# Two-layer post-norm network: q, k and v projected with stationary weights, their stacks laid out through memory

**Trace summary.** How to read it: one execution, slowest core, us unless ns; L and a number is a source line. 1 busy time by engine, 2 the same in 40 slices (tenths; PEclk the granted TensorE clock), 3 DMA queues, 4 the chain that set the end, 5 groups by cost and what they waited for, 6 DMA issues and landing times.

```text
span 910.4 us, 16051 instructions
## 1 busy us (share of the span) xinstructions
PE 748.3 (82%) x5932; PEld 585.7 (64%) x5932; DVE 666.7 (73%) x1631; ACT 509.2 (56%) x929; POOL 538.0 (59%) x442
## 2 busy tenths in 40 slices
PE   4172677888989898989898989898989897978652
PEld 3151545566868686868686868686767776756442
DVE  3836475878888888888888888888888887756120
ACT  0030352748484848484949494848485756673620
POOL 3605050518585858585858586767676673545654
PEclk9576787999999999999999999999999999999976
DMA  6100304040404040403040403122121203030000
GB/s 192 46 13 0 67 14 82 1 82 2 71 25 71 25 71 25 71 24 71 24 72 24 71 25 68 28 56 40 52 43 46 37 37 47 37 47 1 13 13 12
DMA packets 112062, 39.73 MB, mean 44 GB/s; under 512 B 102440, under 2 KB 105456, under 8 KB 111984
## 3 DMA queue, kind: packets, MB, share of 16 engines
q1 hardware_dynamic: 111984, 38.71, 20.6%
HBM read 21.66 MB, written 16.78 MB: 42 GB/s over the span
## 4 chain that ended last, share of the span: by engine, by line
PE 48%; DVE 26%; ACT 14%; POOL 5%; issue 4%; DMA 2%; SPq 0%; POOLq 0%; ACTq 0%; DVEq 0%
ACT kT L808 6%; PE pA L474 6%; PE pC L682 5%; PE pB L579 5%; PE pC L662 4%; PE pS L601 4%; PE pA L492 4%; ACT qT L808 3%; PE pA L504 3%; DVE nmax L1198 3%; PE pA L460 3%; PE pS L639 3%; PE pO L617 3%; PE pA L518 2%; ACT pt L819 2%
## 5 line engine op out<-in xcount | busy, mean ns | idle before, releaser
L1332 POOL TENSOR_TENSOR rn<-ss,minus_half 128x16 f32<-128x16 f32 x64 | 188.5, 2958 | 70.3 <-DVE ss L1010 70.3
L819 ACT ACTIVATE pt<-pS 128x512 f32<-128x512 f32 x256 | 148.5, 608 | 98.8 <-PE pS L601 98.3
L1198 DVE TENSOR_REDUCE nmax<-pB 128x2 f32<-128x512 f32 x256 | 166.3, 684 | 29.7 <-PE pB L579 29.1
L1383 POOL TENSOR_TENSOR hid_lo<-hr,hid 128x512 fp32r<-128x512 f32 x64 | 90.2, 1409 | 15.3 <-ACT hid L859 15.3
L601 PE MATMUL pS<-qT,kT 98*128 98x256 bf16 x512 | 94.9, 280 | 1.6 <-DMA qT<-nmaxT 1.0
L579 PE MATMUL pB<-kT,qT 96*128 96x256 bf16 x512 | 89.6, 277 | 6.7 <-ACT kT L808 3.9
L1364 POOL TENSOR_TENSOR hsum<-hsum,hsq 128x512 f32<-128x512 f32 x48 | 61.1, 1273 | 48.7 <-ACT hsq L852 48.7
L1359 POOL TENSOR_TENSOR hr<-hr 128x512 f32<-128x512 f32 x64 | 70.7, 1105 | 18.3 <-ACT hr L840 17.6
L662 PE MATMUL pC<-x3T,w1T 128*128 128x256 f32 x256 | 72.7, 314 | 8.1 <-DVE x3T_lo L1257 4.9
L617 PE MATMUL pO<-pt,v_ext 128*32 128x256 f32 x1024 | 68.5, 385 | 4.4 <-ACT pt L819 4.4
L808 ACT COPY qT<-pB 96x1024 bf16<-96x1024 bf16 x64 | 61.5, 1016 | 13.4 <-PE pB L568 13.4
(11 more groups left out here) (182 smaller groups left out, 1955.1 us busy)
## 6 DMA issues: line engine op xcount, KB each, us to landing
qkv_scratch<-qkv SPq DMA_DIRECT2D x16, 768.0 KB, 3.2
pos<-qkv_scratch SPq DMA_DIRECT2D x16, 768.0 KB, 7.0
xa<-in_x SPq DMA_DIRECT2D x16, 256.0 KB, 2.8
out_y<-y SPq DMA_DIRECT2D x16, 256.0 KB, 2.0
pt<-in_wfc SPq DMA_DIRECT2D x1, 1024.0 KB, 6.9
pt<-in_wproj SPq DMA_DIRECT2D x1, 1024.0 KB, 5.0
qkv<-in_const SPq DMA_DIRECT2D x1, 512.0 KB, 3.8
x<-in_qkvT SPq DMA_DIRECT2D x2, 256.0 KB
```

The source lines that it names most:

```text
L819: act.activation(pt[:, (h // 4) % 2, h % 4].rearrange("p s n -> p (s n)"), pS[h % 2][:], ACT.Exp).then_inc(S["probs"], 1)
L1198: dve.tensor_reduce(nmax[:, h * SIDES:(h + 1) * SIDES], pB[h % 2][:].rearrange("p (s k) -> p s k", s=SIDES), AX.X, ALU.max, negate=True).t ...
L1332: pool.tensor_tensor(rn[:].rearrange("p s m -> p (s m)")[:, at], ss[:].rearrange("p s m -> p (s m)")[:, at], minus_half[:, at], ALU.pow).t ...
L1383: pool.tensor_tensor(hid_lo[:, 2 * g:2 * g + 2].rearrange("p c n -> p (c n)"), hr[:, g % 2, :], hid[:, 2 * g:2 * g + 2].rearrange("p c n - ...
```

**Old kernel.**

| what | value |
|---|---|
| time, median of 2 runs | 914.78 us (913.83 to 915.73) |
| profiled execution: its time, its span | 912.22 us, 910.4 us |
| TensorE busy | 748.3 us (82%) |
| VectorE busy | 666.7 us (73%) |
| ScalarE busy | 509.2 us (56%) |
| GpSimd busy | 538.0 us (59%) |
| DMA queue q1 | 111984 packets, 38.71 MB, 20.6% of 16 engines |
| mean granted TensorE clock | 0.930 |

**Task.**

```python
qkv = jnp.einsum('bld,ed->ble', x, W_qkv)
qkv = qkv.reshape(b, 3, H, L, D_H)          # of the flat memory: a head is not a slice of columns
Q, K, V = (qkv[:, 0], qkv[:, 1], qkv[:, 2])
scores = jnp.einsum('bhqd,bhkd->bhqk', Q, K) * D_H ** (-0.5)
attn = jax.nn.softmax(scores, axis=-1)
out = jnp.einsum('bhqk,bhkd->bhqd', attn, V)
```

**Change tried.** The projection is turned around: the weights are stationary, the 256 tokens of a batch move, and the result has features on partitions. ScalarE copies the high bfloat16 part of q and k out of PSUM, VectorE subtracts it (`g_rest`), ScalarE rounds the middle part (`g_mid`), VectorE makes the low part (`g_low`). The three parts go to DRAM (`g_out`), and twelve reads per batch lay them straight into the rows of the stacks (`g_in`); splits, stack transposes and their copies are gone. v goes through DRAM too and is transposed by TensorE (`e_vt`). The attention output is copied out of PSUM by ScalarE instead of VectorE (`e_out_sb`), the factor `HD ** -0.5` moves into the exponential, `v_ext` has one buffer instead of two, the preparation of weights becomes steps of the list (`w_`), and `ORDER` is a new list whose entries can shift a step by turns.

```diff
-LAG = dict(p=0, a=1, g=2, b=3, e=4, c=5)
+LAG = dict(w=0, p=0, a=1, g=2, b=3, e=4, c=5)
...
+    "e_score_10 e_score_11 c_hid_2 e_score_12 e_out_2 e_score_13 e_score_14 b_max_0 b_max_1 g_x2t "
+    "e_score_15 b_max_2 b_max_3 e_out_3 b_max_4 b_max_5 w_turn_0:+1 g_qkv_0 b_max_6 c_hid_3 b_max_7 "
+    "e_outt_0 b_max_8 g_qkv_1 b_max_9 e_outt_1 b_max_10 a_cum b_max_11 g_qkv_2 b_max_12 e_ont b_max_13 "
+    "b_max_14 e_wo a_prt b_max_15 a_attn w_turn_1:+1 e_vt:-1 b_maxt_t c_ms a_xt:-1 w_gate c_y g_x1t:-1 "
+    "a_proj_0:-1 e_score_0:-1 e_score_1:-1 g_gate:-1 c_x3t:-1 e_score_2:-1 e_score_3:-1 a_proj_1:-1 "
+    "e_score_4:-1 c_hid_0:-1 e_out_0:-1 e_score_5:-1 e_score_6:-1 c_hid_1:-1 g_mixt:-1 e_score_7:-1 "
+    "e_score_8:-1 g_mix:-1 e_out_1:-1 e_score_9:-1 "
...
+    "c_store:+2 g_out_0:+1 g_v_out:+1 g_out_1:+1 w_load_proj:+1 b_rows:+1 g_in_0:+1 g_out_2:+1 g_in_1:+1 "
+    "g_in_2:+1 w_load w_load_fc g_v_in:+1 p_load "
...
+            def g_out(i, k, n):
...
+                sp.dma_start(scratch[n].rearrange("(u p n) -> p u n", p=P, n=2 * HD),
+                             flat2(qk_part[n]).rearrange("p (u n) -> p u n", n=2 * HD)).then_inc(S[PART_OUT[n]], 16)
+
+            def g_in(i, k, n):
+
+                sp.wait_ge(S[PART_OUT[n]], nth(i, PER[PART_OUT[n]], 16))
...
+                for w, (dst, parts) in enumerate(((qT[k], Q_PARTS), (kT[k], K_PARTS))):
+                    for r, part in enumerate(parts):
+                        if part == n:
+                            sp.dma_start(dst[r * HD:(r + 1) * HD, :].rearrange("d (h n) -> d h n", h=HEADS),
+                                         scratch[n].rearrange("(w h d n) -> w d h n", w=2, h=HEADS, d=HD)[w]
+                                         ).then_inc(S["qk_in"], 16)
...
             def g_qkv(i, n):
...
-                for s in ((n,) if n < 2 else range(SIDES)):
-                    lo, hi = (0, 512) if n < 2 else (512, 768)
...
-                        ins = three_passes(pA[1][:, at:at + hi - lo], (xgT[:, s, c, :], xgT_lo[:, s, c, :]),
-                                           w_qkv[:, c, lo:hi], w_qkv_lo[:, c, lo:hi],
-                                           first=(c == 0), last=(c == CH - 1))
+                for half in range(2):
+                    cols = slice((2 * n + half) * P, (2 * n + half + 1) * P)
                     for c in range(CH):
+                        passes = ((w_qkv, xgT), (w_qkv_lo, xgT), (w_qkv, xgT_lo))
+                        for q, (w, part) in enumerate(passes):
+                            ins = pe.matmul(pA[1][:, half * T:(half + 1) * T], w[:, c, cols], part[:, c, :],
+                                            start=(c == 0 and q == 0), stop=(c == CH - 1 and q == 2))
...
-            def b_stack(i, g):
...
+            def b_max(i, k, h):
+                if h == 0:
+                    pe.wait_ge(S["qk_in"], nth(i, PER["qk_in"], 192))
...
+            def e_vt(i, k):
+                pe.wait_ge(S["v_in"], nth(i, PER["v_in"], 16))
...
+                        ins = pe.transpose(pO[:, (2 * s + a) * P:(2 * s + a + 1) * P],
+                                           v_heads[:, a, s * P:(s + 1) * P], ident)
...
             def g_qkv_sb(i, n):
...
+                act.copy(every_third(qk_part[0], n, cut), bank[:, :, 0:cut])
...
+            def g_mid(i, k):
...
+                act.copy(flat2(qk_part[1]), flat2(qk_rest)
+                         ).then_inc(S["mid_done"], 1)
...
-            def b_stack_sb(i, k, g):
...
+            def e_out_sb(i, g):
...
+                act.copy(oS[:, g, :].rearrange("p (s t j) -> p s t j", s=SIDES, j=BINS),
+                                pO[:, (g % 2) * T:(g % 2 + 1) * T].rearrange("p (j t s) -> p s t j", s=SIDES, j=BINS)
+                                ).then_inc(S["out_sb"], 1)
...
+            def g_rest(i, n):
...
+                dve.tensor_tensor(every_third(qk_rest, n, cut), pA[1][:].rearrange("p (h n) -> p h n", h=2)[:, :, 0:cut],
+                                  every_third(qk_part[0], n, cut), ALU.subtract).then_inc(S["rest_done"], 1)
+
+            def g_low(i, k):
+                dve.wait_ge(S["mid_done"], nth(i, PER["mid_done"], 1))
+                dve.tensor_tensor(flat2(qk_part[2]), flat2(qk_rest),
+                                  flat2(qk_part[1]), ALU.subtract).then_inc(S["low_done"], 1)
...
-            def b_split_q(i, n):
...
-            def b_split_k(i, n):
...
-            def e_out_sb(i, g):
...
-                dve.tensor_copy(oS[:, g, :], pO[:, (g % 2) * T:(g % 2 + 1) * T]).then_inc(S["out_sb"], 1)
```

More of the change, by code:

```diff
@@ L44 @@
 STACK = PARTS * HD
+ROWS = T
+Q_PARTS = (0, 0, 0, 1, 1, 2)
+K_PARTS = (0, 1, 2, 0, 1, 0)
+PART_OUT = ('hi_out', 'mid_out', 'low_out')
 UNITS = HEADS * SIDES
@@ L208, in mega_kernel @@
         x2 = sb("x2", [P, SIDES, D])
-        qkv = sb("qkv", [P, SIDES, 3 * D])
-        pos = sb("pos", [P, 3, UNITS * HD])
+        qk_part = [sb(f"qk_part{n}", [P, 2 * ROWS, 2], BF16) for n in range(3)]
+        qk_rest = sb("qk_rest", [P, 2 * ROWS, 2])
+        vT = sb("vT", [P, ROWS, 2])
+        v_heads = sb("v_heads", [P, 2, T])
         xb = [sb(f"xb{k}", [P, SIDES, D]) for k in range(2)]
[L214 to L217, removed]
+        prep_in = sb("prep_in", [P, HCH * D])
+        v_ext = sb("v_ext", [P, UNITS, 2 * HD])
         qT = [sb(f"qT{k}", [STACK + 2, UNITS * P], BF16) for k in range(2)]
@@ L301, in apart, with turns, turn, by_side @@
             eng.sem_inc(carrier, 1)
[L303 to L319, removed]
+        def turns(eng, steps):
+            def turn(t):
+                for entry in ORDER:
+                    name, _, shift = entry.partition(":")
+                    lag = LAG[name[0]] + int(shift or 0)
+                    if name in steps and 0 <= t - lag < BATCHES and (name[0] != "w" or t == lag):
+                        steps[name](t - lag, (t - lag) % 2)
+            for t in range(BATCHES + max(LAG.values()) + 4):
+                turn(t)
+        def by_side(v):
+            return v[:].rearrange("p c (n s) -> p s c n", s=SIDES)
+        def flat2(v):
+            return v[:].rearrange("p n h -> p (n h)")
+        def tokens(n):
+            return (2 * ROWS - n + 2) // 3
+        def every_third(v, n, count):
+            return v[:, n:n + 3 * (count - 1) + 1:3, :].rearrange("p n h -> p h n")
         block = ctx.enter_context(nc.Block())
@@ L365, in p_load, with g_v_out @@
                 sp.dma_start(xa[k][:], x[i].rearrange("(p s) d -> p s d", s=SIDES)).then_inc(S["x_in"], 16)
-            def g_write(i, k):
+            def g_out(i, k, n):
+                if n == 0:
+                    sp.wait_ge(S["qkv_sb"], nth(i, PER["qkv_sb"], 3))
+                    apart(sp)
+                    if has(i):
+                        sp.wait_ge(S["qk_in"], before(i, PER["qk_in"]))
+                    apart(sp)
+                elif n == 1:
+                    sp.wait_ge(S["mid_done"], nth(i, PER["mid_done"], 1))
+                    apart(sp)
+                else:
+                    sp.wait_ge(S["low_done"], nth(i, PER["low_done"], 1))
+                    apart(sp)
+                sp.dma_start(scratch[n].rearrange("(u p n) -> p u n", p=P, n=2 * HD),
+                             flat2(qk_part[n]).rearrange("p (u n) -> p u n", n=2 * HD)).then_inc(S[PART_OUT[n]], 16)
+            def g_in(i, k, n):
+                sp.wait_ge(S[PART_OUT[n]], nth(i, PER[PART_OUT[n]], 16))
+                apart(sp)
+                if n == 0:
+                    if has(i, 2):
+                        sp.wait_ge(S["score_ready"], before(i, PER["score_ready"], back=2))
+                    apart(sp)
+                for w, (dst, parts) in enumerate(((qT[k], Q_PARTS), (kT[k], K_PARTS))):
[4 more added lines that the diff above has]
+                                         ).then_inc(S["qk_in"], 16)
+            def g_v_out(i, k):
                 sp.wait_ge(S["qkv_sb"], nth(i, PER["qkv_sb"], 3))
@@ L370, in g_write, with g_v_in @@
                 if has(i):
-                    sp.wait_ge(S["pos_in"], before(i, PER["pos_in"]))
+                    sp.wait_ge(S["v_in"], before(i, PER["v_in"]))
                 apart(sp)
[L373 to L377, removed]
+                sp.dma_start(v_scratch.rearrange("(h p n) -> p h n", p=P, n=2 * HD),
+                             flat2(vT).rearrange("p (h n) -> p h n", n=2 * HD)).then_inc(S["v_out"], 16)
+            def g_v_in(i, k):
+                sp.wait_ge(S["v_out"], nth(i, PER["v_out"], 16))
                 apart(sp)
                 if has(i):
-                    sp.wait_ge(S["q_part"], before(i, PER["q_part"]))
+                    sp.wait_ge(S["vt_ready"], before(i, PER["vt_ready"]))
                 apart(sp)
[L382 to L390, removed]
+                sp.dma_start(v_heads[:], v_scratch.rearrange("(a p n) -> p a n", p=P, n=T)).then_inc(S["v_in"], 16)
             def b_rows(i, k):
@@ L405, in c_store @@
```

(108 more changed lines are left out.)

252 lines of the change are left out of this document (106 added, 146 removed), and 35 rows, old and new, of the table ORDER.

**After the run.** Change in run time: +0.83%.

The new kernel takes 920.79 us (median of 21 runs, 913.86 to 925.99) against 914.0 us of the kernel before (20 runs, 907.94 to 921.38): ratio 1.0083, 95% interval 1.0057 to 1.011. It is slightly slower, where a turn 4.7 us shorter was forecast.

A forecast was written before the change was run, and what follows sets the result against it. The prediction took TensorE's work to bound each turn: 43.2 us falling to about 39.2, plus 1 to 3 us idle. About 4.7 us over 16 batches, 75 us, gave 915 - 75 = 840, say 845 us, range 815 to 885.

The forecast's parts named there:

- a turn 4.7 us shorter: Full pipeline: a turn of 46.22 us was to fall to 40.5 to 42 us, counted as about 4.7 us over 16 batches.
- TensorE sets the pace: Full pipeline: TensorE, busy 42.04 of 45 us, bounds the turn, ahead of VectorE at 38.51 and ScalarE at 30.00.
- its work plus 1 to 3 us: Length of a turn: TensorE's work of about 39.2 us plus 1 to 3 us of remaining idle time.
- the sum had 4.0 of a turn: TensorE's work per turn: 4.4 us of transposes removed, 0.44 us for v added, so 43.2 us falls to about 39.2.
- The removed stack work is worth 4.7 us a turn: Building q and k stacks: 64 transposes (4.4 us of TensorE), eight copies and most splitting go; 75 us over 16 batches.
- ScalarE and VectorE lose more than they gain and stay below: Full pipeline: both engines shed more work than the change adds and stay below TensorE's 39.2 us; no separate size given.
- The risk that I named, memory: Queue shared with row maxima: 64-byte writes and twelve reads could delay scores 6 us a turn, about 935 us; slower: 0.07.

**Why the prediction was wrong.**

**Main cause.** A turn still takes 46.2 us because the 3.9 us gained between the feed-forward output and the mix of the experts are lost again: 2.1 us at the second norm, and 1.9 us in the part from that norm's transposes to the next feed-forward output, where the projection's results now leave PSUM in a dearer way. The last is shown by experiment: with ScalarE's copies written side by side and nearly all of VectorE's new subtractions left out, that part fell from 23.7 to 21.8 us, as long as in the kernel before (though with 1.3 us less of TensorE's work in it), and the kernel took 882.1 us, 0.970 of the kernel before, instead of 920.8 us, 1.008 of it. The loss at the norm is read from the trace, and an experiment gave its size; the whole time did not fall by it, as told below. Since the change also brings a new list of steps that moves work between the parts, what the list alone costs or gains was not separated.

**TensorE sets the pace: wrong, and the step that failed.** It was 93% busy (42.04 of 45 us), and I took the time of a turn to be its work plus 1 to 3 us. But every engine walks its list in order, and the lists wait for one another at fixed points, so a turn is a row of parts with different limits. In the kernel before, TensorE was without a gap only from the second norm's transposes to the next feed-forward output (21.61 of 21.86 us busy). The removed transposes stood before that, where it waited 1.75 us for the q stack and where ScalarE's copies were busy throughout (5.92 of 5.92 us). TensorE's work did fall, by 2.3 of 45 us where the sum had 4.0 of a turn (what makes up the difference was not taken apart), and its idle time grew from 3.0 to 5.3 us: what was taken away there came back as waiting. The Trainium skill's page "Perfetto Trace Analysis", section "Identifying the Most-Contended Engine", says that TensorE's busy share is no good measure of how near its limit it is, and its section "Optimization Strategy" that the limiting engine may change between regimes; this trace agrees, with three parts in which TensorE was busy for 90, 84 and 99% and which moved by -3.9, +2.1 and +1.9 us.

**The removed stack work is worth 4.7 us a turn: mis-sized.** The forecast turned 4.4 us of transposes into a turn 4.7 us shorter. Cutting only that work from the kernel before (one transpose in eight, one eighth of each copy and 2 of 32 units of the splits are left) gave 883.3 us, 26.7 us less over 14 batches, or 1.9 us each. In its place TensorE waits 2.05 us for the second norm: the transposes had partly filled time in which it would have waited for the norm. The new kernel is 2 us shorter than this one between the feed-forward output and the mix (14.5 against 16.4 us), 1.1 us of it in TensorE's busy time there (14.19 against 15.28 us); its list of steps is another one, and which move brings that was not tried.

**ScalarE and VectorE lose more than they gain and stay below: right as a sum, wrong as an argument.** ScalarE went from 30.00 to 28.23 and VectorE from 38.51 to 35.53 of 45 us. But the work that left VectorE stood among the steps of the gate, ahead of the mix of the experts (16.48 us busy there before, 9.45 now), and the work that came (three rests of 0.77 us and a low part of 1.21 us, 3.5 us a turn) stands between the row maxima, behind the second norm. There VectorE was busy 19.57 of 21.86 us and is now busy 21.73 of 23.70, more than TensorE with 20.47. Leaving out nearly all of it brought 1.1 us a turn (904.5 us). ScalarE's copies were never priced: I saw copies of 512 columns at 0.58 us and did not ask what writing every third token would cost. A copy of 342 bfloat16 columns takes 1.32 us so and 0.44 us side by side; writing them side by side brought 0.9 us a turn (899.8 us). With both changes together it took 882.1 us, still far from the 845 us forecast.

**Not in the prediction at all: the second norm.** From its moments to its end took 2.0 us before and takes 4.7 us now: GpSimd is still busy with roots for 1 us, its own root takes 1.0 instead of 0.7 us, and the two halves of the norm take 2.40 us instead of 0.74, now that GpSimd runs wide two-operand work (512 columns) beside them; in the kernel before it was taking roots of 16 columns then. Moving the root forward put the norm back to 0.73 us and shortened its part by 1.5 us; the step moved out of its way cost 1.5 us in the next part, so that kernel took 924.3 us.

**The risk that I named, memory: did not occur.** The row maxima land in 1.9 us in both kernels, the DMA share is nearly three times as high (0.23 to 0.60), and in 400 us of full pipeline TensorE waits for no transfer.

**The rest.** In the traces the median full turns are equal, and the two traced executions (912.2 us before, 914.3 us new) differ by only 2.1 us: up to the first feed-forward output the new kernel is 2.5 us longer, over the next eleven turns 3.1 us shorter (two turns of the kernel before lose about 1.2 us each to a lower clock), and from there to the end 2.7 us longer. The rest of the 6.8 us between the medians no trace shows. The times of the new kernel follow its mean granted clock: 914 to 920 us at 0.918 to 0.922, 921 to 926 us at 0.904 to 0.915. In its traced execution the clock was 1.00 from 204 to 790 us; where it is lower in the longer executions, and why, was not tried.

**What to carry to other kernels.**

When each engine works through a list in order, cut a turn at three or four fixed starts and price a change part by part: work taken from a part in which its engine waits is worth less than its length (here 1.9 us a turn where 4.7 was forecast), and work added to a part whose engines have hardly a gap costs time, though not always its full length (here 1.1 us of VectorE's 3.5). Before moving data out of PSUM in another order, look for a row with the same step between written elements, not only the same number of columns. If a new order puts other instructions of GpSimd beside those of VectorE, compare the mean duration of the same instruction before and after: a row that tripled without any change of its own code is a cost of the order.

**What the runs showed of the hardware that had not been expected.**

- ScalarE's copy out of PSUM costs two to three times as much when it writes to every third token (a step of six elements) instead of side by side: 1317 against 444 ns for 342 columns of bfloat16, 699 against 307 ns for 170 columns of float32. VectorE's subtraction out of PSUM with such a target took 776 ns for 342 columns.
- VectorE's norm of one half (128 x 256, float32, SBUF to SBUF) took 1240 ns beside GpSimd's two-operand work on 512 columns, and about 410 ns otherwise. The Trainium skill's page "SBUF — State Buffer", section "Who interferes with whom", says that VectorE's two-port modes and GpSimd exclude one another for whole instructions; the 1240 ns would fit that, though no run shows which mode the norm was in. But while GpSimd took the roots of 16 columns (2.90 us from 360.51 on), both halves of the norm ran in 0.73 us from 360.57 on, so here a running GpSimd instruction did not hold up VectorE for its whole length.
- TensorE's granted clock can fall in the full pipeline, and its busy time just before doesn't tell when. With the stack work and the roots of the kernel before cut, the clock was 0.57 for 4 us after a stretch in which TensorE was busy 8.75 of 12 us, and it fell so in every turn from 304 to 711 us. With the stack work alone cut, TensorE was busy 1.95 of 4 us before the same place in two turns one after the other; the next 4 us were granted 1.00 in the first and 0.63 in the second. The page "TensorE: Matmul & The Clock Gate" of the Trainium skill, section "What's actually happening", says that activity is what releases the throttle; falls behind stretches with waiting agree with that, but the two equal turns show that it doesn't settle a single turn. In the traced execution of the new kernel the clock stayed at 1.00 from 204 to 790 us, so it is no part of the main cause.
